# Cross-attention and mixture FFN on one core: the mask of the experts moves from TensorE products to a multiplication of the gelu results

## The diff under test

- The `mask` products are left out from the second FFN group on. VectorE multiplies gelu's result, in place, with mask rows that hold 1 in the rows of a token's expert and 0 elsewhere.
- The mask rows come from the onehot rows: 8 rows of 512 are stored to DRAM, and two loads spread each of them over 64 partitions, once a group.
- The routing of group n + 1 (gate, logits, onehot) stands before and between the hidden blocks of group n; the transposes of x are those of group n + 2, the statistics those of group n + 3. Five buffers hold x2 in place of two; three of them lie in memory of the attention stage.
- ScalarE takes the rounding copy (hi) of the hidden rows and the normalising from VectorE.
- The W2 products go block by block over all four batches, in four PSUM banks, in place of batch by batch in two.
- The first group keeps the mask products and has an order of its own.

```diff
+
+    mask_dram = [nc.dram_tensor(f"mask_scratch{n}", [E, GT], BF16, kind="Internal").ap() for n in range(2)]
...
+        v_rows = v1[0][:].rearrange("p b h d -> p (b h d)").rearrange("p (k b d) -> p k b d", k=2, b=GB)
+        xf = [xin[0][:], xin[1][:], cin[:], v_rows[:, 0, :, :], v_rows[:, 1, :, :]]
+        XF = len(xf)
+        mask_rows = [part[:, 0:MC // C, :, :].rearrange("p a c t -> p (a c) t") for part in parts]
         onehotT = [sb(f"onehotT{n}", [3 * EP, GT], BF16) for n in range(2)]
-        offhotT = [sb(f"offhotT{n}", [3 * EP, GT], BF16) for n in range(2)]
+        offhotT = sb("offhotT", [3 * EP, GT], BF16)
...
+        def o_ps(n, b):
+            if n > 0 and b >= 2:
+                return pp_ps[b - 2][:, 0:D]
+            return st_ps[:, b % 2 * 512:b % 2 * 512 + D]
 
...
-            wait(sp, f_xn, at(GB, n - 2, GB))
-            wait(sp, f_cp, at(1, n - 2, 1))
+            wait(sp, f_xn, at(GB, n - XF, GB))
+            wait(sp, f_cp, at(1, n - XF, 1))
             sp.wait_ge(st_x2[n % 2], (n // 2 + 1) * 16)
-            sp.dma_start(xin[n % 2][:], src).then_inc(f_ld[n % 2], 16)
+            sp.dma_start(xf[n % XF], src).then_inc(f_ld[n % XF], 16)
...
+            def load_mask(n):
+                rows_n = mask_dram[n % 2]
+                sp.wait_ge(f_oh, at(1, n, 1))
+                wait(sp, f_ml, ML * (n - 2))
+                sp.dma_start(rows_n, onehotT[n % 2][0:E, :]).then_inc(f_md, 16)
+                wait(sp, f_hm, at(MC, n - 3, MC))
+                sp.wait_ge(f_md, 16 * n)
+                for e in range(EC):
+                    of_half = rows_n.rearrange("(m e) t -> e m t", e=EC)[e]
+                    sp.dma_start(mask_rows[n % 2][e * HID:(e + 1) * HID, :, :],
+                                 of_half.unsqueeze(0).broadcast_to([HID, MC, GT])).then_inc(f_ml, 16)
+
             def group(n):
-                if n + 3 <= LAST:
-                    ffn_load(sp, n + 3)
+                if n + XF <= LAST:
+                    ffn_load(sp, n + XF)
+                if n < LAST:
+                    load_mask(n + 1)
                 store(n)
 
-            ffn_load(sp, 2)
+            sp.wait_ge(s_pv, GB * (GROUPS - 1))
+            for n in range(3, XF):
+                ffn_load(sp, n)
...
+                if g == LAST:
+                    sp.wait_ge(s_pp, at(ITEMS, LAST, 4))
+                    ffn_load(sp, 2)
...
+                if n >= 2:
+                    g.tensor_tensor(neg_mean[:], mv[:, :, 0], neg_one[:], ALU.mult).then_inc(f_nm, 1)
+                    pool.wait_ge(f_r12, one)
+                    pool.wait_ge(f_nm, n - 1)
+                    g.tensor_tensor(shift[:], neg_mean[:], rstd[:], ALU.mult).then_inc(f_sh, 1)
...
             def keep_onehot_by_e(n):
+                act.wait_ge(f_ot, at(1, n, 1))
+                wait(act, f_md, 16 * (n - 2))
                 a.copy(onehotT[n % 2][:], onehotT_ps(n)).then_inc(f_oh, 1)
...
+            def hidden_hi(n, m):
+                act.wait_ge(f_hm, at(MC, n - 1, m + 1))
+                a.copy(hT_hi[n % 2][:, m, :].bitcast(F32R), hidden32[m]).then_inc(f_hh, 1)
+
+            def ffn_normalise_by_shift(n):
+                act.wait_ge(f_sh, n - 1)
+                act.wait_ge(f_tr, at(C, n - 1, C))
+                for b in range(GB):
+                    a.activation(xn[:, b, :], xf[n % XF][:, b, :], ACT.Identity, bias=shift[:, b:b + 1],
+                                 scale=rstd[:, b:b + 1]).then_inc(f_xn, 1)
 
...
+            def first_ffn_group():
+                gelu(0, 0)
+                gelu(0, 1)
+                for c in range(C):
+                    keep_xT(1, c)
+                gelu(0, 2)
+                gelu(0, 3)
+                act.wait_ge(st_x2[1], 8 * GROUPS)
+                copy(1)
+                keep_onehot_by_e(1)
+                ffn_normalise_by_shift(2)
+                for c in range(C):
+                    keep_xT(2, c)
+                ffn_normalise_by_shift(3)
+
             def ffn_group(n):
-                if n > 0:
-                    keep_onehot(n)
                 gelu(n, 0)
+                hidden_hi(n, 0)
                 gelu(n, 1)
-                if n > 0:
-                    keep_onehot_by_e(n)
+                if n + 2 <= LAST:
+                    for c in range(C):
+                        keep_xT(n + 2, c)
+                hidden_hi(n, 1)
+                gelu(n, 2)
+                gelu(n, 3)
                 if n < LAST:
-                    for c in range(C):
-                        keep_xT(n + 1, c)
-                for m in range(2, MC):
-                    gelu(n, m)
+                    keep_onehot_by_e(n + 1)
+                hidden_hi(n, 2)
+                hidden_hi(n, 3)
                 if n < LAST:
-                    if n == 0:
-                        act.wait_ge(st_x2[1], 8 * GROUPS)
                     copy(n + 1)
-
-            for n in range(GROUPS):
+                if n + 3 <= LAST:
+                    ffn_normalise_by_shift(n + 3)
+
+            first_ffn_group()
...
+            def mask_hidden(n, m):
+                dve.wait_ge(f_he, at(MC, n, m + 1))
+                dve.wait_ge(f_ml, ML * n)
+                v.tensor_tensor(hidden32[m], hidden32[m], mask_rows[n % 2][:, m, :], ALU.mult).then_inc(f_hm, 1)
+
+            def hidden_hi(n, m):
+                dve.wait_ge(f_he, at(MC, n, m + 1))
+                v.tensor_copy(hT_hi[n % 2][:, m, :].bitcast(F32R), hidden32[m]).then_inc(f_hh, 1)
+
+            def hidden_lo(n, m):
+                dve.wait_ge(f_hh, at(MC, n, m + 1))
+                v.tensor_tensor(hT_lo[n % 2][:, m, :].bitcast(F32R), hidden32[m], hT_hi[n % 2][:, m, :],
+                                ALU.subtract).then_inc(f_hl, 1)
...
+            def first_ffn_group():
+                ffn_stats_of(dve, 2)
+                split_hidden(0, 0)
+                split_hidden(0, 1)
+                keep_logits(1)
+                split_hidden(0, 2)
+                split_hidden(0, 3)
+                route(1)
+                split_xT(1)
+                add(0, 0)
+                add(0, 1)
+                ffn_stats_of(dve, 3)
+                add(0, 2)
+                add(0, 3)
+
             def ffn_group(n):
                 more = n < LAST
-                if 0 < n < LAST:
-                    ffn_normalise(dve, n + 1)
-                if 0 < n <= LAST - 2:
-                    ffn_stats_of(dve, n + 2)
-                for m in range(MC):
-                    split_hidden(n, m)
-                if n == 0:
-                    ffn_stats_of(dve, 2)
-                add(n, 0)
+                if n + 3 <= LAST:
+                    ffn_stats_of(dve, n + 3)
+                mask_hidden(n, 0)
+                if more:
+                    keep_logits(n + 1)
+                hidden_lo(n, 0)
+                mask_hidden(n, 1)
+                if more:
+                    route(n + 1)
+                hidden_lo(n, 1)
+                mask_hidden(n, 2)
+                mask_hidden(n, 3)
+                hidden_lo(n, 2)
+                hidden_lo(n, 3)
                 if more:
                     split_xT(n + 1)
-                add(n, 1)
-                if more:
-                    keep_logits(n + 1)
-                add(n, 2)
-                if more:
-                    route(n + 1)
-                add(n, 3)
-
-            for n in range(GROUPS):
+                for b in range(GB):
+                    add(n, b)
+
+            first_ffn_group()
+            for n in range(1, GROUPS):
                 ffn_group(n)
...
-            def mask(n, m):
+                        mm = t.matmul(h_ps[m % 2], w[:, c, e, :].bitcast(F32R), x[n % 2][:, c, :].bitcast(F32R),
+                                      start=(k == 0 and c == 0), stop=(n > 0 and k == 2 and c == C - 1))
+                if n > 0:
+                    mm.then_inc(f_h, 1)
+
+            def mask(m):
 
                 if m == 0:
-                    pe.wait_ge(f_ote, at(1, n, 1))
-                t.matmul(h_ps[m % 2], far_sel[:, EC * m:EC * (m + 1), :], offhotT[n % 2][:],
+                    pe.wait_ge(f_ote, 1)
+                t.matmul(h_ps[m % 2], far_sel[:, EC * m:EC * (m + 1), :], offhotT[:],
                          start=False, stop=True).then_inc(f_h, 1)
...
-            def output(n, b, parts):
-                o = o_ps[b % 2]
+            def output(n, b, m):
+                o = o_ps(n, b)
                 tok = slice(b * T, (b + 1) * T)
-                if parts[0] == 0:
-                    wait(pe, f_out, at(GB, n, b - 1))
-                for m in parts:
-                    if b == 0:
-                        pe.wait_ge(f_hl, at(MC, n, m + 1))
-                    for k, (h, w) in enumerate(((hT_hi, w2_hi), (hT_hi, w2_lo), (hT_lo, w2_hi))):
-                        t.matmul(o, h[n % 2][:, m, tok].bitcast(F32R), w[:, m, :].bitcast(F32R),
-                                 start=(m == 0 and k == 0), stop=False)
-                if parts[-1] == MC - 1:
```

(129 more changed lines are left out.)

## The computation

```
x, ctx: 128 x 128 x 256 fp32
x = x + attention(layernorm(x), ctx)                       # 16 heads of 16
top1 = argmax(x @ Wg.T)                                    # one of 8 experts for each token
xhat = layernorm(x) without scale and bias
for each expert e:                                         # hidden size 64
    h = gelu((xhat * ln_scale[e] + ln_bias[e]) @ W1[e] + b1[e])
    y = y + (top1 == e) * (h @ W2[e] + b2[e])
out = x + y
```

## Baseline

| | |
|---|---|
| time, median of 3 | 1463.2 us (1460.85 to 1465.98) |
| time of the profiled execution | 1460.63 us |
| its span | 1458.4 us |
| PE, TensorE products | 1412.0 us busy, 97% |
| PEld, TensorE weight loads | 1206.9 us, 83% |
| DVE, VectorE | 1172.7 us, 80% |
| ACT, ScalarE | 872.4 us, 60% |
| POOL, GpSimd | 465.0 us, 32% |
| granted TensorE clock, mean | 0.992 |
| chain that ended last | PE 81%, DVE 14%, issue 3%, ACT 1% |
| core in 1200 to 1300 us (FFN) | PE 100.00, DVE 76.38, ACT 37.91, POOL 40.18 us busy; DMA 0.22 |

### Profiler output for the unedited kernel

One profiled execution on the slowest core, in us unless ns is written; L12 is line 12 of the kernel. 1 busy time (PEld: TensorE's weight loads), 2 busy tenths in 40 slices (PEclk: granted clock), 3 DMA queues, 4 the chain that ended last, 5 costly groups with the idle time before them and its releaser, 6 DMA issues.

```text
span 1458.4 us, 39587 instructions
## 1 busy us (share of the span) xinstructions
PE 1412.0 (97%) x15438; PEld 1206.9 (83%) x15438; DVE 1172.7 (80%) x2880; ACT 872.4 (60%) x1451; POOL 465.0 (32%) x602
## 2 busy tenths in 40 slices
PE   6899999999999999999999999989999999999998
PEld 5788888888888888888888888868888888888887
DVE  4788888888888888888888888777777777777775
ACT  5577776777777777777777677653343434333342
POOL 4223332232223223332323233223343434334340
PEclk8899999999999999999999999999999999999999
DMA  7566656665566556756675666412212222222211
GB/s 186 122 170 178 176 158 158 175 173 161 158 166 176 161 161 170 178 150 170 171 176 143 168 172 172 134 34 87 84 61 74 72 73 73 73 73 72 75 59 44
DMA packets 150480, 190.89 MB, mean 131 GB/s; under 512 B 17631, under 2 KB 101146, under 8 KB 150298
## 3 DMA queue, kind: packets, MB, share of 16 engines
q1 hardware_dynamic: 150298, 188.38, 47.5%
HBM read 53.01 MB, written 33.55 MB: 59 GB/s over the span
## 4 chain that ended last, share of the span: by engine, by line
PE 81%; DVE 14%; issue 3%; ACT 1%; DMA 0%; POOL 0%; SPq 0%; ACTq 0%; DVEq 0%
PE st_ps L1252 13%; PE s_ps L1233 12%; PE pp_ps L1110 9%; PE pp_ps L1083 7%; PE pv_ps L1058 7%; PE st_ps L1044 6%; PE s_ps L1016 6%; PE pp_ps L1118 6%; DVE negmax L747 6%; PE pv_ps L1066 4%; DVE cT_lo L773 3%; PE s_ps L1240 2%; PE pp_ps L1199 2%; DVE negmax_wide L750 2%; PE pp_ps L1104 2%
## 5 line engine op out<-in xcount | busy, mean ns | idle before, releaser
L747 DVE TENSOR_REDUCE negmax<-s_ps 128x8 f32<-128x1024 f32 x256 | 311.4, 1216 | 23.0 <-PE s_ps L1016 23.0
L594 ACT ACTIVATE pT<-st_ps 128x1024 f32<-128x1024 f32 x256 | 262.9, 1027 | 106.0 <-PE st_ps L1044 105.0
L1252 PE MATMUL st_ps<-w_hi,q_packed 128*128 128x256 f32 x1024 | 215.9, 296 | 0.2
L1252 PEld LDWEIGHTS st_ps<-w_hi,q_packed 128*128 128x128 f32 x1024 | 167.9, 189 | 10.3 <-issue 5.9
L472 POOL TENSOR_TENSOR xb<-xin,bo_all 128x256 f32<-128x256 f32 x128 | 90.8, 731 | 263.1 <-DMA x_scratch<-xb 170.6
L1233 PE MATMUL s_ps<-k_packed,w_hi 128*128 128x512 f32 x512 | 171.5, 423 | 0.6 <-ACT pT L648 0.6
L1016 PE MATMUL s_ps<-k_packed,q_packed 96*128 96x128 bf16 x2048 | 158.3, 220 | 9.7 <-DVE negmax L747 5.8
L460 POOL TENSOR_TENSOR q_parts<-q,q_parts 128x1024 bf16<-128x1024 f32 x32 | 68.5, 2140 | 298.2 <-ACT q_parts L588 298.2
L1044 PE MATMUL st_ps<-q_packed,k_packed 98*128 98x128 bf16 x2048 | 158.3, 220 | 0.0
L637 ACT ACTIVATE offhotT<-pv_ps 96x512 bf16<-96x512 bf16 x31 | 18.4, 592 | 222.9 <-PE pv_ps L1220 222.9
L1016 PEld LDWEIGHTS s_ps<-k_packed,q_packed 96*128 96x128 bf16 x2048 | 128.3, 98 | 27.8 <-DVE negmax L747 17.8
(11 more groups left out here) (181 smaller groups left out, 3492.9 us busy)
## 6 DMA issues: line engine op xcount, KB each, us to landing
q_packed<-q_parts SPq DMA_DIRECT2D x192, 256.0 KB, 3.9
k_packed<-k_parts SPq DMA_DIRECT2D x192, 256.0 KB, 4.4
xin<-in_x_dram SPq DMA_DIRECT2D x32, 512.0 KB, 3.9
cin<-in_ctx_dram SPq DMA_DIRECT2D x32, 512.0 KB, 4.0
x_scratch<-xb SPq DMA_DIRECT2D x32, 512.0 KB, 4.5
xin<-x_scratch SPq DMA_DIRECT2D x32, 512.0 KB, 3.9
out_dram<-xb SPq DMA_DIRECT2D x32, 512.0 KB, 2.9
q_packed<-negmaxT SPq DMA_DIRECT2D x128, 8.0 KB
```

The source lines that it names most:

```text
L594: a.activation(pT[u % 2][:], st_ps[:], ACT.Exp, scale=DH ** -0.5).then_inc(s_exp, 1)
L747: v.tensor_reduce(own, s_ps[:].rearrange("p (h s) -> p h s", s=P), AX_X, ALU.max, negate=True).then_inc(s_red, 1)
L1252: t.matmul(o, h[n % 2][:, m, tok].bitcast(F32R), w[:, m, :].bitcast(F32R), start=(m == 0 and k == 0), stop=False)
```

## On the chip

Faster: a run takes 2.1% less time than it did.

The changed kernel takes 1431.3 us (median of 4, 1428.45 to 1433.23) beside 1462.3 us before (median of 4; the table above has 3 of them and 1463.2 us): ratio 0.9787, 95% interval 0.9774 to 0.9800, or 31 us faster. The forecast was faster, by 22 us, and 1432 us at the least.

The account below looks back on a forecast made before the run. The prediction took TensorE to bound the FFN stage, busy for all of 1200 to 1300 us. Sum: 1463.2 - 28 (mask products) + 3 (logits wait) + 3 (first two groups) = 1441 us, range 1432 to 1456 us.

Parts of the forecast that it names:

- The main cause: FFN stage, TensorE: four mask products leave 31 of 32 groups, about 0.9 us a group, about 28 us in all.
- The products that stay leave about 13.9 us a group: FFN group on TensorE: gate, hidden and output products and the transposes stay, about 13.9 us in place of 14.84 us.
- The logits will make TensorE wait, 0.1 us a group, 3 us: Copy of the logits on VectorE: ready about when TensorE arrives, after about 3.4 us; 0.1 us a group allowed, 3 us.
- The first two groups may lose 3 us: Start of the FFN stage: the first two groups, newly ordered, may cost 3 us.
- Store and load of the mask rows come in time: Mask rows through DRAM: in by about 15.2 us after the group's start, wanted at about 16.4 us.
- The rival of a much slower kernel: Store and load 4 us longer hold the multiplications, some 2 us in each of 31 groups: about 1503 us; slower, chance 0.10.
- VectorE and ScalarE have room: FFN group: VectorE takes four multiplications, about 0.69 us each, and gives rounding copies and normalising to ScalarE, which has room.

## Looking back

### Why the prediction was right in kind and too small in size

The time, 1431.3 us, lies just under the range of 1432 to 1456 us: the change took off 31 us where 22 us were forecast.

The main cause is the one that was named. The kernel is bound by TensorE in the FFN stage, and the change takes four mask products out of 31 groups. With nothing but these products left out, the kernel before took 1433.3 us in place of 1462.3, and its period (the time from one group to the next) fell by 0.90 us; put back into the changed kernel they cost 27.4 us and again 0.90 us a group. The forecast had 0.9 us a group and 28 us, from the 0.45 us that two products in a row held TensorE before the transposes.

The Trainium skill, page "TensorE: Matmul & The Clock Gate", section "Back-to-back issue gap", gives 518 cycles at 2.4 GHz for 512 columns, about 0.22 us for a product and 0.86 us for four, by my estimate. The traces agree: 0.22 us each where two stand in a row at a granted clock of 1.00, 0.90 us for four with what their removal does to the neighbours.

Two steps of the forecast failed, and both made it too slow.

- *The products that stay leave about 13.9 us a group.* This step failed, by the most. It took TensorE's full busy time in the kernel before for time without a wait, and put what the new order of the W2 products gives at nothing. A group of the changed kernel takes 13.80 us; the kernel before without its mask products takes 13.93 us. The traces show where the 0.13 us are: in every group of both kernels without the new order TensorE waits for VectorE's lo (the remainder behind rounding) of a hidden block. In the kernel before the first product of block 3 comes 0.2 us late; without the masks it is the first of block 2, 0.13 us late. In the changed kernel the products of a block for all four batches, 12 or more, stand in a row, the lo comes in time, and no such gap is there. Nine more products put ahead of block 3 in the kernel before took its gap away, though not its time, as another wait, for the logits, came up. No run gave the new order alone to the kernel without masks, so that the 0.13 us are this wait is read from the distances of products and not shown by a time. Other costs of moving the gate cancel: 0.20 us beside the gate's old place, 0.20 us at its new one. From group 2 to the end the kernel without mask products took 420.8 us (1430.8 - 1009.97), the changed one 415.6 us (1426.6 - 1011.03), 5.3 us less: some 3.7 us by this wait in 29 groups, 0.8 us as one set of transposes moved to the front, and the rest in the last group.
- *The logits will make TensorE wait, 0.1 us a group, 3 us.* This step failed too. It put the copy of the logits and TensorE's arrival both at 3.4 us after the group's first product (the terms for the copy, 0.70 + 1.40 + 0.4 + 0.69 + 0.3, come to 3.5 us). The copy ended at 3.32 us (1221.44 - 1218.12), TensorE came at 3.66 us (1221.78), and no wait was there. The arrival was sized too early: hidden block 0, the gate and hidden block 1 took 1.58 + 0.58 + 1.50 us. How near the wait was is shown by the run with the gate moved from between the hidden blocks to behind the W2 products: TensorE then came to the logits before their copy and waited 0.31 us, the period rose from 13.84 to 14.35 us, and the kernel took 1447.4 us.

The other steps held:

- *The first two groups may lose 3 us.* From the first hidden product of group 0 to that of group 2 the kernel before took 1009.86 - 976.59 = 33.3 us, without its mask products 32.4 us, and the changed one 1011.03 - 975.06 = 36.0 us. TensorE waits 1.8 us for the logits of group 2 there, and the transposes of group 2 now belong to group 0.
- *Store and load of the mask rows come in time.* The forecast had the onehot rows kept 8.4 us into the group, the store at 2.9 us at most, the load at 3.9 us and the rows in place by 15.2 us, wanted at 16.4. The trace has the store's issue at 8.8 us (1226.95 - 1218.12), 1.35 us for it, loads issued until 11.4 us and landed by about 15.5 us, wanted at 16.2 us. The multiplication starts 0.03 us behind gelu, and none in the whole trace waited for a load. The rival of a much slower kernel did not happen, with about 0.7 us to spare.
- *VectorE and ScalarE have room.* Right in the sum, 11.10 and 9.29 us busy of 13.80, but only thanks to the order of the W2 products, which the prediction passed over. With these products batch by batch as before, TensorE waited 1.5 us a group for the lo of block 2 and the kernel took 1485.3 us, slower than before the change. That this term did no harm was luck as far as the forecast goes.

Added up against the kernel before: masks -29.0 us, first two groups +3.6 us (36.0 beside 32.4 us), later groups -5.3 us, together -30.7 us; measured were -31.1 us. The last two terms come from one profiled execution each. Against the forecast that is 1 us more for the masks, 3 us for a wait that was not there and 5 us in the later groups, less 0.6 us in the first two.

### What to carry to other kernels

Where TensorE is full, a product taken away gives back its spacing in the timeline: that part of this forecast came within 1 us. The work put on other engines instead is free only if its chain fits the order of TensorE's products, so follow the last operand of each stretch and count the products in front of its use. When two arrivals differ by a tenth of a microsecond by your sum, put down both outcomes with a price each, and not a small allowance between them: here one small move, the gate's 0.58 us, turned 0.34 us of slack into a wait of 0.31 us. And a busy share of 100% does not say that TensorE never waits: short waits show only where equal products, here 0.12 us apart, stand 0.2 us or more apart with no other kind of product between them, so read these distances in the stretches that a change will reorder.
